# A gated delta-rule block with an expert layer on one core: VectorE transposes the inverse's factor in 32x32 blocks, the last stage works in phases, and all orders are laid anew

### What does this kernel compute?

```python
# x [8, 512, 256]; 16 key heads, 32 value heads of 128
mod = (silu(c) @ wmod).reshape(8, 6, 1, 256); sa, ca, ga, sb, cb, gb = mod[:, 0..5]
h = layernorm(x) * (1 + ca) + sa
qkvz = h @ W_qkvz.T;  b, a = split(h @ W_ba.T)
q, k, v = split(silu(causal_conv4(qkvz[..., :8192]))); z = qkvz[..., 8192:]
beta = sigmoid(b); g = -exp(A_log) * softplus(a + dt_bias)
# gated delta rule on chunks, q and k normalised
A = -where(strict_tril, (k * beta) @ k.T * decay, 0)
T = solve_triangular(eye - A, eye)                    # the inverse
value_ = T @ (v * beta); k_cumdecay = T @ (k * beta * exp(g))
# step from chunk to chunk
v_new = value_ - k_cumdecay @ state
out = (q * exp(g)) @ state + (q @ k.T * decay) @ v_new
state = state * exp(g_last) + (k * exp(g_last - g)).T @ v_new
attn = (norm_weight * rmsnorm(out) * silu(z)) @ W_out.T
x = x + ga * attn
# expert layer: two of six experts per sample, chosen by the sample's mean
h = layernorm(x) * (1 + cb) + sb
share, e = top_k(softmax(h.mean(axis=1) @ gate_W.T), 2)  # shares divided by their sum
x = x + gb * sum_k(share[k] * (gelu(h @ W1[e[k]] + b1[e[k]]) @ W2[e[k]] + b2[e[k]]))
```

### What does the change do?

In the attention the task XT of TensorE (a transpose of `y_bd` at levels 1 to 5) is gone. VectorE transposes `y_h` in 32x32 blocks within one instruction (task X) into `x_t`, and ScalarE copies the two halves of that to the diagonal blocks of `x_bd`. VectorE's copies into `y_bd` are gone with it; those of the last level into `y_dn` stay. The four orders are new, with three steps of lead in place of four, and the feeds of SyncE come fewer steps ahead, with the first feed of a sample put before the store of the last one. In the first block the modulation and the gate inputs come some iterations later. The expert block now runs in phases: add and normalise all samples (with the reciprocal taken on 128x4 and spread by a matmul), choose the experts of all samples at once, then go through the samples with four weight buffers; the two experts' 352 rows lie in three tiles of 128, 128 and 96 in place of four of 88, and the biases come with the weights.

```diff
-PE_ORDER = ("KS3@1 VT1@2 M4@2 XT4@2 P7@3 TR3@1 Y4@2 OY0@0 M5@2 XT5@2 O3@1 P8@3 Y5@2 KT@3 QT@3 P9@3 Q6@2 XD@2 "
-            "OY1@0 Z6@2 P10@3 D0@2 D1@2 XC@2 ON0@1 ON1@1 N0@2 P11@3 N1@2 KK0@3 KK1@3 P0@4 E0@2 P1@4 W0@2 P2@4 "
-            "TR0@2 E1@2 U0@2 L@3 O0@2 KS1@2 P3@4 XT1@3 M1@3 TR1@2 W1@2 Y1@3 U1@2 O1@2 M2@3 XT2@3 KS2@2 P4@4 Y2@3 "
-            "TR2@2 P5@4 VT0@3 M3@3 XT3@3 U2@2 O2@2 Y3@3 P6@4")
-ACT_ORDER = ("C2@3 SK@3 OQ2@1 XB4@2 C3@3 VK1@2 VX3@1 SQ@3 XB5@2 OT3@1 OQ3@1 KN@3 QN@3 KT@3 XD@2 YC@2 d0@2 d1@2 "
-             "XC@2 GE@3 Z0@3 e0@2 Z1@3 IV0@2 AD@3 VX0@2 C0@4 SV1@3 OT0@2 SV0@3 e1@2 XB1@3 VX1@2 OQ0@2 IV1@2 OT1@2 "
-             "XB2@3 OQ1@2 C1@4 VX2@2 VK0@3 XB3@3 OT2@2")
-DVE_ORDER = ("ST2@1 y3@2 s6@2 s7@2 RR3@1 q4@2 T6@3 T4@3 y4@2 s8@2 s9@2 T5@3 SN0@2 q5@2 T7@3 YA0@0 y5@2 OS0@1 OS1@1 "
-             "s10@2 s11@2 KN@3 QN@3 p6@2 T9@3 YA1@0 SM0@3 T10@3 HT0@1 SM1@3 HT1@1 n0@2 SM2@3 T11@3 SM3@3 n1@2 "
-             "GA0@3 GA1@3 T8@3 GA2@3 GA3@3 SN1@3 SN2@3 VW0@2 AB0@3 AB1@3 ST0@2 y0@3 s0@3 s1@3 RR1@2 T0@4 q1@3 "
-             "VW1@2 y1@3 s2@3 s3@3 ST1@2 q2@3 RR2@2 y2@3 VW2@2 s4@3 s5@3 T1@4 q3@3 T3@4 T2@4")
-POOL_ORDER = ("AL@2 OP@1 PW@3 ON@1 GL@4 QD@3 SL@3 SD1@2 SD2@2")
+PE_ORDER = ("Z6@1 P9@2 D0@1 XC@1 D1@1 ON0@0 N0@1 ON1@0 P10@2 N1@1 KK0@2 KK1@2 P11@2 E0@1 P0@3 W0@1 E1@1 TR0@1 "
+            "P1@3 U0@1 O0@1 L@2 W1@1 KS1@1 P2@3 M1@2 TR1@1 Y1@2 U1@1 O1@1 M2@2 P3@3 KS2@1 VT0@2 Y2@2 VT1@2 TR2@1 "
+            "P4@3 M3@2 P5@3 U2@1 Y3@2 O2@1 M4@2 OY0@0 KS3@1 P6@3 Y4@2 TR3@1 QT@3 M5@2 O3@1 P7@3 Y5@2 P8@3 Q6@2 "
+            "KT@3 XD@2 OY1@0")
+ACT_ORDER = ("Z0@2 Z1@2 e0@1 IV0@1 AD@2 VX0@1 e1@1 SV1@2 OT0@1 C0@3 XB1@2 SV0@2 VX1@1 XB2@2 IV1@1 OT1@1 C1@3 OQ0@1 "
+             "XB3@2 VX2@1 VK0@2 C2@3 VK1@2 OT2@1 XB4@2 OQ1@1 SQ@3 VX3@1 OQ2@1 XB5@2 OT3@1 OQ3@1 SK@3 QN@3 C3@3 "
+             "KT@3 XD@2 KN@3 YC@2 d0@2 d1@2 XC@2 GE@3")
+DVE_ORDER = ("VW0@1 AB0@2 AB1@2 T8@2 ST0@1 y0@2 X1@2 RR1@1 q1@2 VW1@1 y1@2 X2@2 ST1@1 q2@2 RR2@1 y2@2 X3@2 VW2@1 "
+             "T3@3 q3@2 T4@3 y3@2 T5@3 X4@2 ST2@1 q4@2 T0@3 RR3@1 YA0@0 y4@2 SN1@2 X5@2 T1@3 q5@2 T2@3 y5@2 s10@2 "
+             "s11@2 SN0@2 OS0@1 OS1@1 T6@3 p6@2 QN@3 SN2@2 T9@3 YA1@0 KN@3 T7@3 T10@3 HT0@1 T11@3 n0@2 HT1@1 SM0@3 "
+             "SM1@3 SM2@3 n1@2 SM3@3 GA0@3 GA1@3 GA2@3 GA3@3")
+POOL_ORDER = ("OP@0 ON@0 PW@2 GL@3 SL@2 SD1@1 QD@2 SD2@1 AL@2")
...
             pe.wait_ge(consts_in, 16)
-            for it in range(B + 4):
+            for it in range(B + 7):
                 if it < B:
                     mean(it)
                 if 0 <= it - 1 < B:
                     var(it - 1)
-                if it == 1:
+                if it == 3:
                     modulation()
-                if 0 <= it - 4 < B:
-                    gate_inputs(it - 4)
+                if 0 <= it - 7 < B:
+                    gate_inputs(it - 7)
             pe.wait_ge(std_done, B)
             pe.wait_ge(centred, B)
             for j in range(B // 2):
...
-        y_bd, x_bd, y_dn, x_dn = (sb(n, [P, U, CH], BF) for n in ("y_bd", "x_bd", "y_dn", "x_dn"))
+        x_t, x_bd = sb("x_t", [P, U, HB], BF), sb("x_bd", [P, U, CH], BF)
+        y_dn, x_dn = sb("y_dn", [P, U, CH], BF), sb("x_dn", [P, U, CH], BF)
...
-            FEEDS = ((out_weights, 2), (gate_rows, 4), (weights, 5), (gate_cols, 4), (tap_rows, 4),
-                     (gate_exps, 2), (rows, 5))
+            FEEDS = ((weights, 3), (gate_cols, 3), (out_weights, 1), (gate_exps, 1), (rows, 4),
+                     (tap_rows, 3), (gate_rows, 3))
 
...
             def sample(b, first):
+                if first:
+                    sp.sem_inc(y_free, 1)
+                feed(b, 0)
                 if not first:
                     store(Step(b * KH - 1, 1, b * (KH // 2) - 1), b - 1)
-                for kh in range(2):
                     sp.sem_inc(y_free, 1)
-                    feed(b, kh)
+                sp.sem_inc(y_free, 1)
+                feed(b, 1)
                 with sp.Fori(1, KH // 2 - 3) as k2:
                     for u in range(2):
...
-                elif name == "XT":
-                    t.wait(pe, "ybd", n * 2)
-                    if n == 1:
-                        t.wait(pe, "x12", back=1)
-                    else:
-                        t.wait(pe, "xbd", n - 1)
-                    for u in range(U):
-                        last = pe.transpose(p_tr_h[:, u * P:(u + 1) * P], y_bd[:, u, :], ident_h[:])
-                    last.then_inc(s["x_mm"], 1)
...
                 elif name == "XB":
-                    t.wait(act, "x_mm", n)
+                    t.wait(act, "xt_done", n)
                     if n == 1:
                         t.wait(act, "y_mm", back=1)
                     else:
                         t.wait(act, "y_mm", n - 1)
-                    act.activation(x_bd[:].rearrange("p u i -> p (u i)"), p_tr_h, ACT.Copy).then_inc(s["xbd"], 1)
+                    for block in (slice(0, HB), slice(HB, P)):
+                        last = act.activation(x_bd[block, :, block], x_t[block], ACT.Copy)
+                    last.then_inc(s["xbd"], 1)
                 elif name == "XD":
...
+                elif name == "X":
+                    t.wait(dve, "y_done", n)
+                    if n == 1:
+                        t.wait(dve, "xbd", back=1)
+                    else:
+                        t.wait(dve, "xbd", n - 1)
+                    dve.transpose(x_t[:].rearrange("p u f -> p (u f)"), y_h[:].rearrange("p u f -> p (u f)"))\
+                       .then_inc(s["xt_done"], 1)
                 elif name == "s":
-                    level, n = divmod(n, 2)
-                    t.wait(dve, "y_done", level + 1)
-                    if level == LEVELS - 1:
-                        t.wait(dve, "xt6", back=1)
-                        t.wait(dve, "d_mm", back=1)
-                        dve.tensor_copy(y_dn[half(n), :, half(n)], y_h[half(n)]).then_inc(s["ydn"], 1)
-                    else:
-                        if level == 0:
-                            t.wait(dve, "x_mm", back=1)
-                        else:
-                            t.wait(dve, "x_mm", level)
-                        dve.tensor_copy(y_bd[half(n), :, half(n)], y_h[half(n)]).then_inc(s["ybd"], 1)
+                    t.wait(dve, "y_done")
+                    t.wait(dve, "xt6", back=1)
+                    t.wait(dve, "d_mm", back=1)
+                    dve.tensor_copy(y_dn[half(n - 10), :, half(n - 10)], y_h[half(n - 10)]).then_inc(s["ydn"], 1)
...
+    ROWS = ((0, 0, P, 0, 0), (0, P, F, 1, 0), (1, 0, 2 * P - F, 1, F - P), (1, 2 * P - F, F, 2, 0))
+    TILES = (P, P, 2 * F - 2 * P)
+    WB = 4
...
+        x, h = sb("ex_x", [P, B, KT, S]), sb("ex_h", [P, B, KT, S])
+        std, diag = sb("ex_std", [P, B, NC]), two("ex_diag", [P, NC, P])
+        y, xsq, eps = two("ex_y", [P, KT, S]), two("ex_xsq", [P, KT, S]), sb("ex_eps", [P, 1])
+        w_gate, h_sum = sb("w_gate", [P, KT, E]), sb("h_sum", [P, KT, B])
+        logit, prob = sb("logit", [B, 8]), sb("prob", [B, 8])
+        top, top_at = sb("top", [B, 8]), sb("top_at", [B, 8], U32)
+        stat, share, spread = sb("stat", [B, 4]), sb("share", [B, 2]), sb("spread", [B, 2, B])
+        share_all = sb("share_all", [P, 3, B])
+        w1, w2 = [sb(f"w1_{n}", [P, KT, 2 * F + 2]) for n in range(WB)], [sb(f"w2_{n}", [P, 3, D + 1]) for n in range(WB)]
+        b2w = two("b2w", [P, KT])
+        act_t, out_t = two("act_t", [P, 3, S]), two("out_t", [P, KT, S])
+        p_h, p_gate = [pb(f"p_h{n}") for n in range(3)], pb("p_gate")
+        p_o = [pb(f"p_o{n}") for n in range(4)]
+        p_mean, p_var, p_inv = p_o[0:2], p_o[2:4], p_h[0:2]
+
...
+            def load(b):
+                if b >= 2:
+                    sp.wait_ge(summed, b - 1)
+                    sp.sem_inc(passed, 1)
+                sp.dma_start(x[:, b], io["x"][b]).then_inc(xy_in[b % 2], 16)
+                sp.dma_start(y[b % 2][:].rearrange("p k t -> p (k t)"), scratch["y"][b]).then_inc(xy_in[b % 2], 16)
+
+            def weights(b):
+                if b == 0:
+                    sp.wait_ge(gstep, CHOSEN)
+                    sp.sem_inc(passed, 1)
+                if b >= 2:
+                    sp.wait_ge(w_got[b % 2], b // 2 * 6 * 16)
+                    sp.sem_inc(passed, 1)
+                if b >= WB:
+                    sp.wait_ge(down_mm, (b - WB + 1) * KT)
+                    sp.sem_inc(passed, 1)
+                e = [sp.value_load(top_at[b:b + 1, k:k + 1], min_val=0, max_val=E - 1) for k in range(2)]
+                for k in range(2):
+                    sp.dma_start(w1[b % WB][:, :, k * (F + 1):(k + 1) * (F + 1)], io["w1"][e[k], :, :, k:k + F + 1])\
+                      .then_inc(w_got[b % 2], 16)
+                for k, r0, r1, tile, at in ROWS:
+                    sp.dma_start(w2[b % WB][at:at + r1 - r0, tile, :], io["w2"][e[k], r0:r1]).then_inc(w_got[b % 2], 16)
+
+            def send(b):
+                sp.wait_ge(out_done, (b + 1) * KT)
```

(273 more changed lines are left out.)

181 lines of the change are left out of this document (16 added, 165 removed).

### What did one profiled run look like?

How to read it: one execution, slowest core, us unless ns; L and a number is a source line. 1 busy time by engine, 2 the same in 40 slices (tenths; PEclk the granted TensorE clock), 3 DMA queues, 4 the chain that set the end, 5 groups by cost and what they waited for, 6 DMA issues and landing times. The chain is left out here.

```text
span 5704.4 us, 144819 instructions
## 1 busy us (share of the span) xinstructions
PE 5245.8 (92%) x43641; PEld 3604.9 (63%) x43896; DVE 4753.3 (83%) x9899; ACT 4238.4 (74%) x9122; POOL 1944.3 (34%) x1431
## 2 busy tenths in 40 slices
PE   5899999999999999999999999999999999999856
PEld 3566666666666666666666666666666666666622
DVE  3788888888888888888888888888888888888744
ACT  3677777777777777777777777777777777777622
POOL 1333333333333333333333333333333333333300
PEclk7999999999999999999999999999999999999978
DMA  3121212121212121212121212121111112111021
GB/s 130 59 72 56 74 56 78 56 74 56 78 56 74 56 74 60 74 56 74 56 78 56 74 56 77 57 71 60 68 66 65 65 62 72 61 69 61 23 79 55
DMA packets 185262, 377.15 MB, mean 66 GB/s; under 512 B 89952, under 2 KB 94432, under 8 KB 185056
## 3 DMA queue, kind: packets, MB, share of 16 engines
q1 hardware_dynamic: 185184, 376.33, 19.1%
HBM read 360.00 MB, written 16.25 MB: 66 GB/s over the span
## 5 line engine op out<-in xcount | busy, mean ns | idle before, releaser
L670 PE MATMUL p_proj<-hid,w_in 128*128 128x512 f32 x3072 | 1632.6, 614 | 176.2 <-ACT z_t L888 146.6
L1022 DVE SCALAR_TENSOR_TENSOR conv<-pre,taps,conv 128x512 f32<-128x512 f32 x1536 | 1190.9, 789 | 47.8 <-ACT conv L883 35.6
L1229 POOL TENSOR_TENSOR o_sc<-o_sc,neg_half 128x8 f32<-128x8 f32 x128 | 211.1, 1650 | 1667.9 <-DVE o_sc L1159 1667.9
L936 ACT ACTIVATE x_bd<-p_tr 128x1024 bf16<-128x1024 bf16 x640 | 651.0, 1017 | 80.3 <-PE p_tr L727 80.2
L670 PEld LDWEIGHTS p_proj<-hid,w_in 128*128 128x128 f32 x3072 | 485.8, 191 | 252.7 <-ACT z_t L888 190.6
L1096 DVE TENSOR_TENSOR y_h<-p_lev,y_h 128x512 bf16<-128x512 f32 x640 | 441.2, 689 | 158.3 <-PE p_lev L733 158.3
L1196 POOL TENSOR_TENSOR low<-g_row,consts 128x1024 f32<-128x1024 f32 x128 | 300.7, 2349 | 666.4 <-ACT dec L921 666.2
L864 PE MATMUL p_out<-h_t,w_out 128*128 128x512 f32 x1024 | 502.0, 613 | 0.8 <-DVE h_t L1164 0.8
L1075 DVE SCALAR_TENSOR_TENSOR ga<-p_out,neg_c,dec 128x256 f32<-128x256 f32 x1024 | 423.1, 473 | 79.0 <-issue 77.6
L1224 POOL TENSOR_TENSOR state_dec<-state,g_exp 128x256 f32<-128x256 f32 x256 | 156.9, 613 | 957.5 <-DVE state L1151 643.6
L1088 DVE TENSOR_TENSOR q_h<-p_lev,consts 128x512 bf16<-128x512 f32 x640 | 437.3, 683 | 2.8 <-PE p_lev L718 2.8
(11 more groups left out here) (209 smaller groups left out, 12921.8 us busy)
## 6 DMA issues: line engine op xcount, KB each, us to landing
w_in<-in_w_in SPq DMA_DIRECT2D x128, 768.0 KB, 4.3
hid<-h_scratch SPq DMA_DIRECT2D x128, 512.0 KB, 5.4
g_row<-rows_scratch SPq DMA_DIRECT2D x128, 512.0 KB, 3.4
e_row<-exp_rows_scratch SPq DMA_DIRECT2D x128, 512.0 KB, 3.7
w_out<-in_w_out SPq DMA_DIRECT2D x128, 256.5 KB, 2.7
w<-in_w SPq DMA_DIRECT2D x32, 176.0 KB
x<-in_x SPq DMA_DIRECT2D x8, 512.0 KB, 10.4
h_scratch<-x SPq DMA_DIRECT2D x8, 512.0 KB, 2.6
```

Source lines behind the costliest of these rows:

```text
L670: last = pe.matmul(p_proj[tile % 2][:], w_in[p][:, kt, tile * P:(tile + 1) * P], hid[p][:, kt, :], start=(kt == 0), stop=(kt == KT - 1))
L936: act.activation(x_bd[:].rearrange("p u i -> p (u i)"), p_tr_h, ACT.Copy).then_inc(s["xbd"], 1)
L1022: dve.scalar_tensor_tensor(conv[:, tile, :], pre[:, tile, j:j + S], taps[p][:, tile, j:j + 1], conv[:, tile, :], ALU.mult, ALU.add).then_i ...
```

### What were the times without the change?

| | before |
|---|---|
| median of 3 runs | 5707.17 us (5705.51 to 5712.14) |
| the profiled execution, time | 5706.21 us |
| the profiled execution, span | 5704.4 us |
| TensorE (PE) busy | 5245.8 us, 92% |
| TensorE weight load (PEld) | 3604.9 us, 63% |
| VectorE (DVE) | 4753.3 us, 83% |
| ScalarE (ACT) | 4238.4 us, 74% |
| GpSimd (POOL) | 1944.3 us, 34% |

### What was expected?

TensorE was taken to bound the loop, with VectorE equally full after the change. 5707 - 333 (loop) - 84 (last stage) - 10 (fill and drain) = 5280 us, 8 times in 10 between 5215 and 5375.

### Did it help?

Faster: a run takes 6.2% less time than it did.

| | before | after |
|---|---|---|
| median | 5707.84 us (4 runs, 5705.51 to 5712.14) | 5352.3 us (4 runs, 5348.5 to 5353.16) |
| ratio | | 0.9375 (95% interval 0.9359 to 0.9391) |
| span of the profiled execution | 5704.4 us | 5350.3 us |

The kernel is 355 us faster. The first view is busy time by stretch of the changed kernel, as the earlier trace rows of before: the stretch, then TensorE, its weight loads, VectorE, ScalarE, GpSimd, granted clock, DMA.

A forecast was written before the change was run, and what follows sets the result against it.

The forecast's parts named there:

- the loop with its fill and drain: 128 loop steps: 41.0 to 38.4 us each, -333 us, plus about -10 us for fill and drain.
- the last stage: Expert block after the loop: 274 us before, 190 us forecast, -84 us.
- The step that failed: Loop: TensorE is the limit, busy 780.5 of 820 us, so removing its transposes shortens each 41.0 us step.
- 3.05 us of transposes taken away: Loop, TensorE: all 40 transposes per step go, 3.05 us, so its busy time falls from 39.0 to 36.0 us.
- some loss in meshing: Loop: fixed orders on equally full TensorE and VectorE will not mesh at 95%, so 38.4 us per step, not 38.0.
- one iteration less of fill and drain: Around the loop: one iteration less of fill and drain, about -10 us.
- The block transpose itself: Loop, VectorE: five block transposes of 128x512 per step at 0.6 us each replace ten half copies of 287 ns.
- ScalarE's copies: Loop, ScalarE: five copies of 1017 ns become ten of 64x512 at 0.6 us each, +0.9 us, no limit.
- The forecast of 90 us for the products: Last stage: twelve and twelve records for sixteen and sixteen, 10.6 us a sample, 90 us with edges.
- The part ahead of it: Last stage before the products: 80 us for adding, normalising, one choice and first weights, plus 20 us of imperfect overlap.
- its allowance for overlap: Last stage: 20 us added for imperfect overlap, within the 190 us.

The follow-up runs named there:

- the three cuts: Changed kernel with ScalarE's second x_bd copy one unit wide, two z projections' second half and taps T8 and T11 64 columns wide, all at once: 5540.3 us.

### Why the time was forecast to the right side and within the range, and why the loop gave less

**The sum by stages.** Of 427 us forecast, 355 came (5707.8 to 5352.3 us). Forecast were 343 us for the loop with its fill and drain, 84 for the last stage and none for the first. The traces gave 224.9 us from the first projection to the last addition into `y_acc` (5286.5 to 5061.6 us), 104.5 in the last stage (275.4 to 170.9) and 24.7 ahead of the loop (142.5 to 117.8). The range held because the two smaller stages gave 45 us more than forecast, against 118 us less in the loop. That is luck: a third of the loop's 343 us did not come.

**The step that failed: what bounds the loop.** The forecast said that TensorE limits it, and so that 3.05 us of transposes taken away, with some loss in meshing, are 2.6 us per step. The step fell from 40.92 to 39.12 us, 1.80 us, and TensorE's busy time from 38.9 to 37.2 us per step, 1.7 in place of 3.05. The 3.05 us was also the wrong size: busy time counts the last 0.16 us of each burst, over which the next already runs; a transposing task of eight holds TensorE's order for 0.45 us, five are 2.24. But the cause is deeper. With seven of eight transposes left out of the kernel before, and the loop as it was but for that, it took 5674.3 us, 35 us less, where their slots alone would give 250. TensorE was busy 95% of the loop and still its work was not the limit. The 10 us forecast for one iteration less of fill and drain had no working behind it; fill and drain grew by 3.7 us.

**No single engine is.** In the changed kernel, 1.2 us per step less on TensorE took off 6 us in all, 1.0 us less on VectorE 2 us, and 1.9 us less on ScalarE 23 us, where a limiting engine would have given 130 to 240. The reading that fits these runs is that the step is a closed path through fixed orders and semaphores of several engines, with other paths of nearly the same length beside it: cutting one engine's work only shows the next path. Two taps picked because they lay on the path that the trace gave changed nothing either (5345.9 us). With the three cuts at once the kernel even took 5540.3 us: the small VectorE instruction that makes `neg_c` then came just behind the start of a GpSimd product and lasted 2.2 us in place of 0.16 in half of the steps, with TensorE waiting 2.6 us and its clock falling; the steps without either took 38.7 us. That such paths set the step is an inference from these null results; a walk back through the trace gives a different path by how it settles near-ties, and no cut that lay on every path was found and run.

**The main cause of the outcome, 225 of the 355 us, is the new transpose and the new orders of the loop together.** The other 129 us are the last stage in phases and the later gate products of the first block. With the block transposes put into the old orders the kernel took 5799.0 us, 90 more than before (41.59 us per step); with the new orders but TensorE's transposes put back it took 5884.2 us (43.33 us per step); with both, 5352.3 (39.12 us). Neither variant had orders laid for it, so this doesn't say that TensorE's transposes could not do as well with orders of their own; it says that neither half, as run, carries the gain. The orders' half also holds the feeds that come fewer steps ahead, which no run took apart. Which move in the new orders is worth how much stays open. A candidate that the traces show is GpSimd's product for `q_dec`, 2.9 us: before, it ran between GpSimd's product that starts a step's decay and the select that ends it, 5.22 us from start to start; after, it runs behind the select, and the two are 3.47 us apart. That is 1.75 us, near the 1.80 that the step lost, but the move was not tried alone, so this is not shown.

**The block transpose itself was sized nearly right.** Forecast 0.6 us, measured 0.71 (3.55 us per step, for 2.87 us of copies); ScalarE's copies 0.6 and 0.629. VectorE's union of busy time fell all the same, from 35.7 to 34.1 us per step, since two small instructions of 128x8 and 128x4 went from 1375 and 892 ns to 156 and 154. With these two moved in VectorE's old order they fell in the same way and the kernel took 5725.8 us, 12 more: VectorE's wait for TensorE's `p_b` grew by the same 2.0 us per step. There the hold cost nothing, as a wait stood behind it; the 2.2 us hold of `neg_c` with the three cuts, where TensorE waited for what comes from it, was not free.

The Trainium skill's page Perfetto Trace Analysis, section Identifying the Most-Contended Engine, says to optimize the engine of highest occupancy first, but to judge TensorE's headroom by the arithmetic done against the peak or by the busy share of its weight loads, and not by its matmul busy share. The forecast went by the matmul busy share, 95%. In the changed kernel the weight loads were busy 64% and VectorE 87%, which by that rule puts VectorE first; the trace disagrees with it here, as 1.0 us per step off VectorE gave 2 us.

**The last stage.** The forecast of 90 us for the products, 10.6 us per sample, met 95.4 us from the first product to the end (5254.9 to 5350.3), at 5.16 + 5.15 us per sample with no gap between them, except ahead of the last sample's second product (3.3 us, and 7.09 us for the product itself). The part ahead of it was forecast at 100 us with its allowance for overlap and took 75.5 us (5179.4 to 5254.9): eight samples follow each other on VectorE every 5.8 us, and the choice is made once. The term that was mis-sized is this one.

**The first block was left out of the sum.** Its change of order looked neutral; the trace of before had TensorE idle for 30.2 us ahead of the gate products, waiting for ScalarE, and with these products three iterations later it waits 0.2 us for ScalarE and the last of them starts at 69.1 us in place of 95.1. That share, 24.7 us, is read from the traces and was not isolated by a run, nor was the last stage's. The two together stand apart from the loop: outside the 127 steps the kernels with the old first and last stage spent 508 us (before) and 515 (block transposes in the old orders), those with the new ones 383 (after) and 380 (TensorE's transposes in the new orders).

### What carries over to other kernels?

Where every engine runs a fixed order with semaphores and several are 80 to 95% busy, don't price a removed task by its busy time on the fullest engine: follow the waits of one step all the way round, and then ask for the second path and for the small VectorE instructions that start close to a long GpSimd one. A path read from a trace is no price either: two taps picked from it gave nothing, so try the cut. A change of such a loop and the laying of its orders are one change, and a test of half of it needs its own orders. Look at the short stages too: 129 of the 355 us came from 7% of the time, where one glance at what an engine waited for was enough.
